# Single-head steps, a PSUM bank table and new engine orders in a fused attention and graph-layer kernel

**Profiler page.** The page is one execution under the profiler, slowest core; times in us unless marked ns, Lnnn a source line. Parts: engine busy times, 40 slices in busy tenths (PEclk is TensorE's granted clock), DMA queues, the critical chain, the costliest instruction groups (busy, mean ns, idle before and its releaser), DMA issues.

```text
span 2238.2 us, 48650 instructions
## 1 busy us (share of the span) xinstructions
PE 1964.5 (88%) x14134; PEld 1809.7 (81%) x14134; DVE 1513.6 (68%) x5026; ACT 1447.4 (65%) x4703; POOL 442.2 (20%) x620
## 2 busy tenths in 40 slices
PE   4789989888989889899889898988898989998985
PEld 4588888878888888888878888888888888888875
DVE  4477776667776677776667677667777667777663
ACT  4477666677666677666667766667766667766652
POOL 0011221211221211221221222121122121122121
PEclk8699999999999999999999999999999999999997
DMA  6112222112222112222112222111222211222100
GB/s 166 54 41 60 68 68 54 48 46 55 68 68 53 47 50 54 68 68 63 44 47 50 68 68 68 43 50 43 68 68 68 50 47 39 68 68 68 44 25 9
DMA packets 132836, 128.80 MB, mean 58 GB/s; under 512 B 21954, under 2 KB 132804, under 8 KB 132804
## 3 DMA queue, kind: packets, MB, share of 16 engines
q1 hardware_dynamic: 132804, 128.42, 23.5%
HBM read 40.25 MB, written 12.58 MB: 24 GB/s over the span
## 4 chain that ended last, share of the span: by engine, by line
PE 49%; ACT 20%; issue 16%; DVE 9%; POOL 4%; SPq 1%; ACTq 1%; DMA 0%; DVEq 0%; POOLq 0%
PE bank L430 8%; PE bank L425 7%; ACT junk L688 7%; PE bank L426 7%; ACT prob L693 6%; PE bank L415 5%; PE bank L520 5%; PE bank L417 4%; PE bank L416 4%; PE bank L534 4%; ACT pt L703 3%; PE bank L505 2%; POOL ex L1050 2%; PE bank L573 1%; ACT cz L780 1%
## 5 line engine op out<-in xcount | busy, mean ns | idle before, releaser
L693 ACT ACTIVATE prob<-prob,nmax 128x256 f32<-128x256 f32 x768 | 380.3, 498 | 0.0
L688 ACT ACTIVATE junk<-prob 128x256 bf16<-128x256 f32 x768 | 309.6, 406 | 5.3 <-DVE nmax L866 3.6
L1050 POOL TENSOR_TENSOR ex<-ex,adjT 128x256 f32<-128x256 f32 x128 | 92.9, 747 | 1106.3 <-ACT ex L764 1106.3
L425 PE MATMUL bank<-h_hi,w_hi 128*128 128x256 f32 x1152 | 297.1, 287 | 16.4 <-ACT h_hi L727 15.0
L866 DVE CUSTOM_DVE_ANT_0 prob<-bank,adj_in 128x256 f32<-128x256 f32 x768 | 279.3, 420 | 39.2 <-PE bank L505 24.9
L426 PE MATMUL bank<-h_hi,w_lo 128*128 128x256 f32 x1152 | 290.3, 281 | 0.0
L749 ACT ACTIVATE m_hi<-bank 128x512 fp32r<-128x512 f32 x192 | 110.3, 592 | 231.2 <-PE bank L430 231.2
L883 DVE TENSOR_SCALAR prob<-prob,rsum 128x256 f32<-128x256 f32 x768 | 251.3, 390 | 6.8
L520 PE MATMUL bank<-ident,prob 128*128 128x128 f32 x1536 | 222.7, 291 | 36.2 <-DVE prob L883 36.2
L520 PEld LDWEIGHTS bank<-ident,prob 128*128 128x128 f32 x1536 | 187.6, 150 | 80.8 <-DVE prob L883 54.1
L920 DVE TENSOR_TENSOR m_lo<-bank,m_hi 128x512 fp32r<-128x512 f32 x192 | 132.0, 688 | 171.3 <-ACT m_hi L749 171.3
(11 more groups left out here) (128 smaller groups left out, 5040.3 us busy)
## 6 DMA issues: line engine op xcount, KB each, us to landing
stack<-qk_part SPq DMA_DIRECT2D x1152, 64.0 KB, 2.0
xin<-in_x_dram SPq DMA_DIRECT2D x32, 384.0 KB, 3.8
x<-in_x_dram SPq DMA_DIRECT2D x32, 384.0 KB, 3.5
out_dram<-cz SPq DMA_DIRECT2D x32, 384.0 KB, 2.5
adj_in<-in_adj_dram SPq DMA_DIRECT2D x32, 256.0 KB, 2.7
prob<-in_L_gnn_Wq_dram SPq DMA_DIRECT2D x3, 192.0 KB, 2.5
prob<-in_L_gnn_Wk_dram SPq DMA_DIRECT2D x3, 192.0 KB, 3.0
prob<-in_L_gnn_Wv_dram SPq DMA_DIRECT2D x3, 192.0 KB, 6.7
```

The source lines that it names most:

```text
L425: pe.matmul(o, lh, rh, start=k == 0, stop=False)
L688: act.activation(junk[:, n, :], prob[:, g % 2, h % 2, n, :], ACT.Abs, accum_out=asum[:, h, n:n + 1]).then_inc(s_abs, 1)
L693: act.activation(p, p, ACT.Exp, bias=nmax[:, h, n:n + 1], scale=-1.0, accum_out=esum[:, h, n:n + 1]).then_inc(s_exp, 1)
L1050: pool.tensor_tensor(ex[:, J, :], ex[:, J, :], adjT[:, J, :], ALU.mult).then_inc(u_adj, 1)
```

**Old kernel.**

- median of 3 runs: 2248.4 us (2242.51 to 2249.2)
- profiled execution, its time and span: 2239.89 us, 2238.2 us
- TensorE matmul busy: 1964.5 us, 88% of the span
- VectorE busy: 1513.6 us, 68%
- ScalarE busy: 1447.4 us, 65%
- GpSimd busy: 442.2 us, 20%
- mean granted TensorE clock: 0.965
- chain that ended last: PE 49%, ACT 20%, issue 16%, DVE 9%, POOL 4%

**Task.**

```python
# part A: attention, residual, layer norm
q, k, v = x @ Wq.T, x @ Wk.T, x @ Wv.T + bv            # 12 heads of 32
scores = einsum('bqhd,bkhd->bhqk', q, k) * scale + adj + adj
scores = where(any(scores != 0, -1), scores, -inf)
p = nan_to_num(softmax(scores))
x = layernorm(x + (einsum('bhqk,bkhd->bqhd', p, v).reshape(b, n, h) @ Wo.T + bo))
# part B: two graph layers; part C: residual, layer norm
h = x
for l in range(2):
    u = (h @ (h @ W_left[l].T).T) on and above the diagonal, the W_right product below it
    e = exp(u / sqrt(384)) * adj
    ctx = (e / (e.sum(2) + 1e-10)) @ (h @ W_lin[l].T + b_lin[l])
    h = relu(layer_norm(ctx, ln_a[l], ln_b[l]))
x = layernorm(x + h)
```

**Modification.** The steps `XT`, `ht`, `lin`, `u`, `e`, `ctx`, `V`, `O`, `S` and `T` become steps of one tile or one head. A table gives each PSUM tile its bank, in all eight banks; before it writes a tile, TensorE waits for the last reader of the tile that had the bank before. The order of all five engines is new. Cut to its core, with TensorE's order and one step of each kind:

```diff
             "pe": [
-                ("XT",), ("QK", 0), ("QK", 1), ("ht", 0), ("m", 0, 0), ("QK", 2), ("S", 0), ("m", 0, 1),
-                ("m", 0, 2), ("S", 1), ("V",), ("u", 0), ("S", 2), ("lin", 0), ("T", 0), ("ctx", 0), ("S", 3),
-                ("T", 1), ("ht", 1), ("PV", 0), ("T", 2), ("S", 4), ("m", 1, 0), ("S", 5),
-                ("lin", 1), ("T", 3), ("m", 1, 1), ("m", 1, 2), ("PV", 1), ("T", 4), ("u", 1),
-                ("T", 5), ("PV", 2), ("O",), ("ctx", 1), ("AT",),
+                ("XT", 0), ("XT", 1), ("ht", 0, 0), ("QK", 0), ("ht", 0, 1), ("QK", 1), ("m", 0, 0),
+                ("m", 0, 1), ("m", 0, 2), ("S", 0), ("S", 1), ("lin", 0, 0), ("S", 2), ("u", 0, 0), ("S", 3),
+                ("u", 0, 1), ("QK", 2), ("S", 4), ("T", 0), ("T", 1), ("S", 5), ("lin", 0, 1), ("S", 6),
+                ("ctx", 0, 0), ("ctx", 0, 1), ("S", 7), ("T", 2), ("T", 3), ("V", 0), ("S", 8), ("V", 1),
+                ("ht", 1, 0), ("T", 4), ("ht", 1, 1), ("T", 5), ("S", 9), ("PV", 0), ("S", 10), ("m", 1, 0),
+                ("lin", 1, 0), ("T", 6), ("m", 1, 1), ("T", 7), ("S", 11), ("m", 1, 2), ("PV", 1), ("T", 8),
+                ("lin", 1, 1), ("u", 1, 0), ("T", 9), ("T", 10), ("T", 11), ("u", 1, 1), ("PV", 2), ("O", 0),
+                ("O", 1), ("ctx", 1, 0), ("ctx", 1, 1), ("AT",),
             ],
...
+        BANKS = {
+            0: [("S", 1), ("QK", 2), ("S", 7), ("PV", 0), ("O", 1)],
+            1: [("QK", 0), ("S", 5), ("T", 2), ("S", 8), ("S", 10), ("T", 11), ("AT",)],
+            2: [("XT", 0), ("QK", 1), ("S", 0), ("S", 4), ("T", 3), ("T", 5), ("T", 7), ("T", 8), ("T", 9)],
+            3: [("S", 3), ("T", 0), ("V", 0), ("T", 4), ("T", 6), ("PV", 1), ("PV", 2)],
+            4: [("XT", 1), ("S", 2), ("T", 1), ("S", 6), ("V", 1), ("S", 9), ("S", 11), ("T", 10), ("O", 0)],
+            5: [("ht", 0, 0), ("ht", 0, 1), ("m", 0, 1), ("u", 0, 0), ("ctx", 0, 0), ("m", 1, 0), ("u", 1, 1)],
+            6: [("m", 0, 2), ("u", 0, 1), ("ht", 1, 0), ("m", 1, 1), ("lin", 1, 1), ("ctx", 1, 0)],
+            7: [("m", 0, 0), ("lin", 0, 0), ("lin", 0, 1), ("ctx", 0, 1), ("ht", 1, 1), ("lin", 1, 0),
+                ("m", 1, 2), ("u", 1, 0), ("ctx", 1, 1)],
+        }
+        def bank_free(pe, unit, ta, tb, first_a, first_b):
+            row = [s for s in ORDERS["pe"] if s in BANK and BANK[s] == BANK[unit]]
+            k = row.index(unit)
+            older = [(s, ta if s[0] in A_STEPS else tb) for s in reversed(row[:k])]
+            before_a = (tb if ta is None else None if first_a else ta - 1)
+            before_b = None if tb is None or first_b else tb - 1
+            older += [(s, before_a if s[0] in A_STEPS else before_b) for s in reversed(row)]
+            for s, t in older:
+                if t is not None:
+                    done, per, k = READ[s]
+                    pe.wait_ge(done, at(t, per, k))
+                    return
...
                     if name == "T":
-                        g, = arg
-                        for i in range(2):
-                            h = 2 * g + i
-                            pe.wait_ge(s_norm, at(ta, HEADS, h + 1))
-                            if g == 0:
-                                pe.wait_ge(v_out, at(ta, NT, i + 1))
-                            else:
-                                pe.wait_ge(pt_out, at(ta, HEADS, h - 1))
+                        h, = arg
+                        pe.wait_ge(s_norm, at(ta, HEADS, h + 1))
...
                     if name == "u":
-                        l, = arg
-                        pe.wait_ge(m_lo_s, at(tb, 6, 3 * l + 3))
-                        for J in range(NT):
-                            b_bank_free(pe, l, f"U{J}", tb, first_b)
+                        l, J = arg
+                        for c in range(HC):
+                            if J == 0:
+                                pe.wait_ge(m_lo_s, at(tb, 6, 3 * l + c + 1))
...
-                        if g == 0:
-                            dve.wait_ge(adj_ld, at(ta, 16, 16))
-                            if not first_a:
-                                dve.wait_ge(pt_full, at(ta - 1, HEADS, HEADS))
-                        elif g >= 2:
-                            dve.wait_ge(pt_full, at(ta, HEADS, 2 * g - 2))
+                        if h == 0:
+                            dve.wait_ge(adj_ld, at(ta, 16, 16))
+                        if h >= PER:
+                            dve.wait_ge(pt_full, at(ta, HEADS, h - PER + 1))
+                        elif not first_a:
+                            dve.wait_ge(pt_full, at(ta - 1, HEADS, HEADS - PER + h + 1))
```

More of the change, by code:

```diff
@@ L77, in adj_resnorm_kernel @@
         v = sb("v", [P, NT, H])
-        prob = sb("prob", [P, 2, 2, NT, N])
+        prob = sb("prob", [P, PER, NT, N])
         junk = sb("junk", [P, NT, N], mybir.dt.bfloat16)
@@ L268, in adj_resnorm_kernel @@
[L268 to L274, removed]
@@ L277, in adj_resnorm_kernel @@
-        LATE_AFTER = {"pool": {}, "sp": {"QK": 2, "V": 6}}
-        for eng in ("pe", "act", "dve"):
[L279 to L294, removed]
+                ("affine",), ("keep",), ("residual",), ("e", 0, 0), ("e", 0, 1), ("ctx", 0), ("bo",),
@@ new lines, in adj_resnorm_kernel @@
+                ("e", 1, 0), ("e", 1, 1), ("O",), ("ctx", 1), ("AT",),
+            ],
+        }
+        READ = {}
+        for u in range(2):
+            READ["XT", u] = (xt_lo, 2, u + 1)
+        for m in range(HC):
+            READ["QK", m] = (qk_lo, HC, m + 1)
+            READ["PV", m] = (ot_lo, HC, m + 1)
+        for n in range(NT):
+            READ["V", n] = (v_out, NT, n + 1)
+            READ["O", n] = (o_sum, NT, n + 1)
+        for h in range(HEADS):
+            READ["S", h] = (s_neg, 2 * HEADS, 2 * h + 2)
+            READ["T", h] = (pt_out, HEADS, h + 1)
@@ new lines, in adj_resnorm_kernel @@
+        READ["AT",] = (at_done, 1, 1)
+        for l in range(LAYERS):
+            for u in range(2):
+                READ["ht", l, u] = (h_lo_s, 4, 2 * l + u + 1)
+                READ["lin", l, u] = (l_lo_s, 4, 2 * l + u + 1)
+                READ["u", l, u] = (u_mask, 4, 2 * l + u + 1)
+                READ["ctx", l, u] = (z_ready, 4, 2 * l + u + 1)
+            for u in range(HC):
+                READ["m", l, u] = (m_lo_s, 6, 3 * l + u + 1)
+        BANKS = {
[7 rows of a table added]
+            7: [("m", 0, 0), ("lin", 0, 0), ("lin", 0, 1), ("ctx", 0, 1), ("ht", 1, 1), ("lin", 1, 0),
+                ("m", 1, 2), ("u", 1, 0), ("ctx", 1, 1)],
+        }
@@ new lines, in adj_resnorm_kernel, with of @@
+        BANK = {unit: k for k, units in BANKS.items() for unit in units}
+        LATE_AFTER = {"pool": {}, "sp": {"QK": 2, "xres": 6}}
+        for eng in ("pe", "act", "dve"):
+            LATE_AFTER[eng] = {"QK": 2, "S": 1}
+        def of(unit):
+            return bank[BANK[unit]]
+        def bank_free(pe, unit, ta, tb, first_a, first_b):
[10 more added lines that the diff above has]
+                    return
@@ L459, in body @@
                         turn_slice(arg[0])
+                    unit = (name, *arg)
+                    if unit in BANK:
+                        bank_free(pe, unit, ta, tb, first_a, first_b)
+                        o = of(unit)
                     if name == "XT":
+                        u, = arg
                         pe.wait_ge(x_in, at(ta, 16, 16))
-                        for u, cs in enumerate(((0, 1), (2,))):
-                            if not first_a:
[L464 to L469, removed]
+                        for c in ((0, 1), (2,))[u]:
+                            for n in range(NT):
+                                mm = pe.transpose(o[:, (c % 2) * N + n * P:(c % 2) * N + (n + 1) * P],
+                                                  xin[:, n, c * P:(c + 1) * P], ident[:, :])
+                        mm.then_inc(xt_full, 1)
                     if name == "QK":
                         m, = arg
[L472 to L481, removed]
+                        first_hi = ((xt_hi, at(ta, 2, 1)), None, (xt_hi, at(ta, 2, 2)))
+                        first_lo = ((xt_lo, at(ta, 2, 1)), None, (xt_lo, at(ta, 2, 2)))
                         for half, w in enumerate((Q_, K_)):
@@ L509, in body @@
-                    if name == "T":
-                        g, = arg
-                        for i in range(2):
-                            h = 2 * g + i
-                            pe.wait_ge(s_norm, at(ta, HEADS, h + 1))
-                            if g == 0:
-                                pe.wait_ge(v_out, at(ta, NT, i + 1))
-                            else:
-                                pe.wait_ge(pt_out, at(ta, HEADS, h - 1))
[L518 to L522, removed]
+                        n, = arg
@@ new lines, in body @@
+                        pe.wait_ge(xt_lo, at(ta, 2, 2))
+                        for c in range(HC):
+                            mm = mm3(o[:, 0:H], xo_hi[:, c, n * P:(n + 1) * P], xo_lo[:, c, n * P:(n + 1) * P],
```

(192 more changed lines are left out.)

301 lines of the change are left out of this document (91 added, 210 removed), and 27 rows, old and new, of the table ORDERS.

**Outcome.** Change in run time: -9.9%.

The changed kernel takes 2023.51 us (2022.11 to 2025.78) against 2245.45 us for the kernel before in the same series: a ratio of 0.9015, 95% interval 0.899 to 0.904.

The account below looks back on a forecast made before the run. The prediction took TensorE to bound the steady part, with gains only from its idle time. From 2248 us it took 160 us of waits and added 31 us for a new one: 2119 us, range 2045 to 2195.

Parts of the forecast that it names:

- TensorE bounds the steady part: In a 67 us stretch, about one loop turn, TensorE is busy 60.75 us, VectorE 46.46 and ScalarE 44.45.
- The wait for `cz`: Ahead of the second layer's transposes: 89.7 us of waiting gone, filled by eighteen more matmuls, some 3.1 us an occasion.
- The waits for `xo_hi` and layer 0's `h_hi`: Ahead of projections, with `XT` and `ht` now apart from them: waits of 17.0 and 15.0 us, 32.0 us counted as gone.
- Half of the waits for `pt` (transposed probabilities) and `prob` (normalised ones) goes: In attention, `pt` ahead of the products with V: half of 76.8 us goes, since each head turns as soon as possible.
- A new wait for the layer norm: At layer 0's `ht`, now right after `XT` and ahead of the projections: about 1 us left, 31 us in all.
- time can only come from TensorE's idle time: Steady loop: no engine but TensorE is near the turn's length, so gains come only from its gaps; named waits total 198.5 us.
- The way to the other side: Single-head steps make VectorE's and ScalarE's queues wait; six head transposes a turn wait 1.1 us: 205 us more, 2324; slower 0.11.

**Why the time fell further than predicted.**

**Main cause.** TensorE takes its steps in order, and in the new order nearly every step finds its operand and its PSUM bank ready when its turn comes. Its idle time fell from 273.7 to 116.9 us, and its busy time from 1964.5 to 1907.1 us, with the same 14134 matmuls. No single part does it. With the two V tiles taken out of the gap ahead of `cz` the kernel took 2194.6 us; with part A's tiles in their old banks 2174.3 us; with head 11's scores moved five blocks forward 2209.3 us; the changed kernel takes 2023.5. Each of the three costs 151 to 186 us, together far more than the 222 us gained, so the parts don't add up: order and banks must fit each other. And V's better place put into the kernel before took 2266.6 us (0.6% more than before), with two more blocks moved 2284.0 us (1.8% more), since the wait went to the next operand or bank that was not ready: in the first of them the wait for `cz` fell from 89.7 to 7.7 us, and three others rose from 15.4 to 125.9. Single-head steps on TensorE matter less: with most heads in pairs there the kernel took 2059.5 us. What the new orders of the other engines, and the other steps split into tiles, are worth by themselves, no run shows.

**TensorE bounds the steady part: right.** In a stretch of 60 us it is now busy for 58.42 us, VectorE for 47.34 and ScalarE for 44.87.

**The wait for `cz`, the normalised result of layer 0, goes, since V's eighteen matmuls fill the gap ahead of its transposes: right.** It fell from 89.7 to 10.8 us. With V put earlier, out of the gap, it was back at 85.1 us.

**The waits for `xo_hi` and layer 0's `h_hi` go, since the transposes that feed them now stand apart from the projections that read them, 32.0 us: right.** 0.3 us is left.

**Half of the waits for `pt` (transposed probabilities) and `prob` (normalised ones) goes, 38 of 76.8 us, since each head turns as soon as it can: too small, and the reason is only part of it.** 64.4 us went. With heads in pairs again on TensorE, except the scores of heads 8 to 11, 23.6 us of waits for `pt` came back ahead of the last head transposes, the wait for `prob` stayed small (8.0 us), and the kernel took 2059.5 us, 36 us more. What stands between a transpose and its use matters as much: with one `u` tile taken away from ahead of the last product with V, 39.3 us of waits for `pt` came back and the kernel took 2063.8 us, 40 us more.

**A new wait for the layer norm, 31 us, as only twelve `ctx` matmuls and ten transposes (2.1 and 1.3 us) are left to fill it: right.** It is 25.6 us. Near 1000 us these took 2.1 and 1.3 us, and a wait of 0.73 us followed.

**The step that failed: "time can only come from TensorE's idle time".** The sum put the change of TensorE's busy time at nothing, since no matmul goes; it fell by 57.4 us. With the measured sizes, the terms of the sum give 78.9 + 31.7 + 64.4 - 25.6 = 149.4 us against the 129 of the prediction; other waits give 7.4 more. Idle time alone, 156.8 us, would have given about 2089 us, inside the range; the busy time took the result out of it. Most of that is the clock. In the kernel before, behind a wait of 2.64 us for `cz`, the granted clock stood at 0.50, 1.2 GHz, for about 3.4 us, and the sixteen matmuls of one product with V took 1.94 us instead of 1.07. TensorE was busy at half clock for 117.8 us before and 46.5 us after; half the difference, 35.7 us, is what this cost, by estimate. So the waits cost more than their own length; the mean clock of 0.965 stood on the page before. Two runs that bring a long wait back show it. With V put earlier TensorE's idle time grew by 109.0 us and its busy time by 61.2, of which the same working from the half clock gives 60.4. With head 11's scores early the idle time grew by 123.7 us and the busy time by 59.8, with the mean clock down to 0.951. The other 22 us or so of the 57.4 are not accounted for by any run here.

**The way to the other side, single-head steps that block each other's queues so that head transposes wait, did not occur.** The transposes' waits for `prob` are 7.7 us in all. The nearest thing is one misplaced step: head 11's scores, put right behind head 10's, waited for VectorE's reduction of head 9, which had their bank, 125.5 us in all, and all independent work behind them waited too. The Trainium skill, page PSUM — Partial Sum Buffer, section Engine vs sequencer instructions, says that matmuls start and complete in program order; this run agrees: the projections of layer 1 that stand next in the list started 0.59 us behind these scores, after a wait of 3.85 us.

**What to carry to other kernels.**

On an engine with an in-order list, take a wait away by asking what stood there to hide it and what that block hid where it came from; in this kernel's old list, moving one block or three only moved the wait. Choose the order and the banks together: a tile must be placed late enough that the last reader of its bank is done, or everything behind it waits. When a wait of TensorE is priced, look at the granted clock and the durations right behind it, and add what the matmuls at half clock cost.

**What was not expected of the hardware.**

The clock fell at some waits and not at others of nearly the same length. In the kernel before it fell to 0.50 about 1.6 us after a wait of 2.64 us had ended, while a wait of 2.53 us one turn later left it at 1.00. With V put earlier it fell inside a wait of 2.63 us, 0.8 us before its end; with heads in pairs inside a wait of 3.85 us, 1.4 us before its end; with V moved in the kernel before, 0.9 us after a wait of 2.20 us. What decides it, no run here shows. With the old banks of part A TensorE's largest regular wait in the stretch read was 2.05 us, the idle time 253.8 us in all, and the mean clock 0.979, almost as high as in the changed kernel: 151 us slower almost without any slower matmul (busy 1919.4 against 1907.1 us).
